# A convolution thread with a later mixing matmul, and its last four steps in the next loop body

### What does this kernel compute?

```python
def conv(x, f1_w, f1_b, f2_w, f2_b, v_w, v_b):        # twice
    x5 = x.reshape(B, 32, 16, 6, 6)
    patches = x5.reshape(B, 32, 16, 3, 2, 3, 2)
    m  = squeeze_excite(patches.mean(axis=(2, 4, 6)))  # relu of a sum over heads, then spread again
    mx = squeeze_excite(patches.max(axis=(2, 4, 6)))
    gate = sigmoid(upsample_3_to_6(m * v_w[0] + mx * v_w[1] + v_b[0]))
    return x5 * gate + x5
x = x + conv0(group_norm(x)); x = x + conv1(group_norm(x))
t = to_tokens(x)                                       # 128 samples x 36 tokens x 512
t = t + attention(layer_norm(t))                       # 16 heads of 32, q and k from Wq, Wk, masked
t = t + quantised_dense(layer_norm(t))                 # rows to 127 steps, ternary weights
t = t + grouped_attention(layer_norm(t))               # 32 query heads over 8 key heads, biases
t = t + w2 @ gelu(steps_of_0.1(w1 @ layer_norm(t)))    # 512 -> 2048 -> 512
x = from_tokens(t)
```

### Which lines change?

`MIX_AFTER` goes from 5 to 7: in each of the two convolutions the mixing matmul and VectorE's reading of it come two steps later in the conv thread, which has 45 steps in place of 41. The last four steps (`LATE_CONV`) of a group's conv thread are taken in the following loop body. One generator now runs through the conv threads of all loop bodies; `steady_conv` turns the first four C letters of a body into steps of the group before (left out in the first body) and the others into steps of the new one. The body behind the loop ("late") takes the last four steps. The letter strings of all engines are new, and SyncE stores the output of stage B ahead of the conv rows. No instruction's work changes. The new strings of `FIRST` for the other engines (about as long, with more C) are left out of the diff below.

```diff
--- before.py
+++ after.py
@@ -360,7 +360,8 @@
 
 
 
-        MIX_AFTER = 5
+        MIX_AFTER = 7
+        LATE_CONV = 4
         CONV_STEPS = 31 + 2 * MIX_AFTER
         SUM_AT = []
         for j in range(len(tiles)):
@@ -372,46 +373,46 @@
 
             return SUM_AT.index(u) if u in SUM_AT else None
         EARLY = (
-            'CCCCCCWCCCCCCCCWCCCCCCWCCCCCCCCWCCCCCWCCCCCCCC')
+            'CCCCCCWCCCCCCCCCCWCCCCCCWCCCCCCCCCWCCCCCCWCCCCCCCC')
         FIRST = {
             'pe': (
-                'WWACAWCCAWCCAWCACCCWCAWCCCACCAWCACACWCWCCCACACWAWCACWACCWCCC'
-                'CCWCWCCACCWACAWAAADADDDCACAADDDDDDAADDDDDADDDADADADDADADDDDD'
-                'DDAADDADDDDADDADDADAAA'),
+                'WWACAWCCAWCCAWCACCCWCCAWCCCCACCAWCACACWCWCCCACACWAWCCACWACCW'
+                'CCCCCCWCWCCACCWACAWAADDDDCCADADDDDDADAADDDDDDDADADDDDADDADDA'
+                'DDADDDADDAADDADDDDAADDADDADAAA'),

...
         LOOP = {
             'pe': (
-                'BBBBABBBABAABABABABABABABABABBABBABABBBAABABABABABABBABBACAA'
-                'BBBBCACABABACABACCBACCCACBCBCCBCCCBBCBACBCBCACCCCBCCCCABAACB'
-                'BCBCBCACBCCBCBCCCCBACBA'),
+                'BBBBABBBCABACABACBABCABABABABABABBABBABABBBAABABABABABABBABA'
+                'CBAABBBBCACABABACABACCBACCCACBCBCCBCCCBBCBACBCBACBCCCCCCACBA'
+                'ABCBCBCBCCABCCBCCBBCACACBCC'),
             'act': (
-                'BBBBABBBABAABABABABABABABABABBABBABABBBAABABABABABABBABBCAAB'
-                'BABBCCABBACCAABACACCCCCBCACCBCACBBBCBBCABCBCCCACCBCCCCBACAAC'
-                'BCCBBBCACBCBCBCCCCBACBA'),
+                'BBBBABBBABAABACBABCABACBABACBABABBABBABABBBAABABABABABABBABA'
+                'BAABBBBCCACABABACABACCBACCCACBCBCCBCCCBBCBACBCBACBCCCCCCACBC'
+                'ACCACCBBCBCBCCABCCCBCBCBAAB'),
             'dve': (
-                'BBBBABBBABBAABABABABABABABAABBABBABABBBAABABABABABABBBABCAAB'
-                'BBBABCACAABABCAACCCCCBCCACBCCACBCBBBCBACBCBCACBCCBCACACACCBC'
-                'BBBCACCBBCBCCCCBCCACCBA'),
+                'BBBBABBBCABACABACBABCABABABABABABBABBABABAABABBABBABABABBABA'
+                'CBAABBBBCACABABACABACCBACCCACBCBCCBCCCBBCBACBCBACBCCCCCCACBC'
+                'ACCACCBBCBCBCCABCCCBCBCBAAB'),
             'pool': (
-                'BBBBABBBABAABABABABABABABABABBABBABABBBAABABABABABABBABBCAAB'
-                'BABBCCABAABCCAABCACCCCCBCACCBCACBBBCBBCABCBCCCACCBCCCCBACAAC'
-                'BCCBBBCACBCBCBCCCCBACBA'),
+                'BBBBABBBABAABACBACABABCBABCABABABBABBABABBBAABABABABABABBABA'
+                'BAABBBBCCACABABACAACCABCCCABCCCCBCCBCBCACBBCBABCBCCCCACCCBAA'
+                'BCBCBCCBCBACBCCBCBBCACACBCC'),
         }
         BOTH = {e: x.replace('C', '') for e, x in LOOP.items()}
         STEPS_A = BOTH['pe'].count('A')
@@ -420,8 +421,18 @@
 
             for which in order:
                 next(threads[which])
-            for which in set(order):
+            for which in set(order) - {"S"}:
                 assert next(threads[which], None) is None, which
+
+        def steady_conv(order, early, rest):
+
+            kept = []
+            for which in order:
+                if which == "C":
+                    kept.append("S" if (early if kept.count("S") + kept.count("-") < LATE_CONV else rest) else "-")
+                else:
+                    kept.append(which)
+            return "".join(kept).replace("-", "")
 
         def conv_name(i):
             return i if isinstance(i, int) else "loop"
@@ -452,11 +463,13 @@
             begin("first", 0)
             run(FIRST[name], A=stage_a(0, True), W=w, C=conv(1, early[1]), D=conv(2, early[0]))
             begin("loop", 0)
+            convs = (None for i in range(3, NG) for _ in conv(i, steady))
             for i in range(NG - 3):
                 begin(f"both{i}", i)
-                run(LOOP[name], A=stage_a(i + 1, True), B=stage_b(i), C=conv(i + 3, steady))
+                run(steady_conv(LOOP[name], i > 0, True), A=stage_a(i + 1, True), B=stage_b(i), S=convs)
             begin("late", NG - 3)
-            run(BOTH[name], A=stage_a(NG - 2, True), B=stage_b(NG - 3))
+            run(steady_conv(LOOP[name], True, False), A=stage_a(NG - 2, True), B=stage_b(NG - 3), S=convs)
+            assert next(convs, 0) == 0
             begin("tail", NG - 2)
             run(BOTH[name], A=stage_a(NG - 1, False), B=stage_b(NG - 2))
             begin("end", NG - 1)
@@ -808,8 +821,8 @@
 
                     sp.wait_ge(pv_mm[2].sem, pv_mm[2].n(i + 1, GS))
                     conv_in(i + 3, steady)
+                    store(i)
                     conv_out(i + 3, steady)
-                    store(i)
                 sp.wait_ge(bk_ok[2].sem, bk_ok[2].n(NG - 2, GS))
                 sp.wait_ge(cout.sem, cout.n(NG - 1, 16))
                 load(NG - 1)
```

More of the change, by code:

```diff
@@ L374, in build @@
         EARLY = (
-            'CCCCCCWCCCCCCCCWCCCCCCWCCCCCCCCWCCCCCWCCCCCCCC')
+            'CCCCCCWCCCCCCCCCCWCCCCCCWCCCCCCCCCWCCCCCCWCCCCCCCC')
         FIRST = {
             'pe': (
-                'WWACAWCCAWCCAWCACCCWCAWCCCACCAWCACACWCWCCCACACWAWCACWACCWCCC'
-                'CCWCWCCACCWACAWAAADADDDCACAADDDDDDAADDDDDADDDADADADDADADDDDD'
-                'DDAADDADDDDADDADDADAAA'),
+                'WWACAWCCAWCCAWCACCCWCCAWCCCCACCAWCACACWCWCCCACACWAWCCACWACCW'
+                'CCCCCCWCWCCACCWACAWAADDDDCCADADDDDDADAADDDDDDDADADDDDADDADDA'
+                'DDADDDADDAADDADDDDAADDADDADAAA'),
             'act': (
-                'WACAWWCCAWCCAWCACCCWCAWCCCACCAWCCACAWCWCCCACACWAWCACWACCWCCC'
-                'CCWCWCCACCWACAWAAADADDDCACAADDDDDDAADDDDDADDDADADADDADADDDDD'
-                'DDAADDADDDDADDADDADAAA'),
+                'WWACAWCCAWCCAWCACCCWCCAWCCCCACCAWCACACWCWCCCACACWAWCCACWACCW'
+                'CCCCCCWCWCCACCWACAWAADDDDCCADADDDDDADAADDDDDDDADADDDDADDADDA'
+                'DDADDDADDAADDADDDDAADDADDADAAA'),
             'dve': (
-                'WACAWWCCAWCCAWCACCCWCAWCCCACCAWCACACWCWCCCACACWAWCACWACCWCCC'
-                'CCWCWCCACCWACAWAAADADDDCACAADDDDDDAADDDDDDDADADADADDADADDDDD'
-                'DDAADDADDDDADDADDADAAA'),
+                'WWACAWCCAWCCAWCACCCWCCAWCCCCACCAWCACACWCWCCCAWCACWACCACWACCW'
+                'CCCCCCWCWCCACCWACAWAADDDDCCADADDDDDADAADDDDDDDADADDDDADDADDA'
+                'DDADDDADDAADDADDDDAADDADDADAAA'),
             'pool': (
-                'WACAWWCCAWCCAWCACCCWCAWCCCACCAWCACACWCWCCCACACWAWCACWACCWCCC'
-                'CCWCWCCACCWACAWAAADADDDCACAADDDDDDAADDDDDADDDADADADDADADDDDD'
-                'DDAADDADDDDADDADDADAAA'),
+                'WWACAWCCAWCCAWCACCCWCCAWCCCCACCAWCACACWCWCCCACACWAAWCACCWCCW'
+                'CCCCCCWACWCCACACWAACWDDADDACCDDADDADADDDDDADDADDDDDDDADDADDA'
+                'DDADDDADDAADDADDDDAADDADDADAAA'),
             'sp': (
-                'WACAWWCCAWCCAWCACCCWCAWCCCACCAWCACACWCWCCCACACWAWCACWACCWCCC'
-                'CCWCWCCACCWACAWAAADADDDCACAADDDDDDAADDDDDADDDADADADDADADDDDD'
-                'DDAADDADDDDADDADDADAAA'),
+                'WWACAWCCAWCCAWCACCCWCCAWCCCCACCAWCACACWCWCCCACACWAWCCACWACCW'
+                'CCCCCCWCWCCACCWACAWAADDDDCCADADDDDDADAADDDDDDDADADDDDADDADDA'
+                'DDADDDADDAADDADDDDAADDADDADAAA'),
         }
```

### Where does the old version spend its time?

One profiled execution on the slowest core, in us unless ns is written; L12 is line 12 of the kernel. 1 busy time (PEld: TensorE's weight loads), 2 busy tenths in 40 slices (PEclk: granted clock), 3 DMA queues, 4 the chain that ended last, 5 costly groups with the idle time before them and its releaser, 6 DMA issues.

```text
span 2555.9 us, 54000 instructions
## 1 busy us (share of the span) xinstructions
PE 2275.5 (89%) x21540; PEld 1762.1 (69%) x21540; DVE 1834.8 (72%) x4601; ACT 1445.0 (57%) x3347; POOL 575.6 (23%) x931
## 2 busy tenths in 40 slices
PE   1557999999999999999999999999999999999988
PEld 0345777777777777777777777777777777776756
DVE  5776678767777876876787677777768767767654
ACT  3654655556565555656565565656556555655634
POOL 0111222222122222212222221222223122222202
PEclk9658898998999899898999989998998989999979
DMA  4310000000000000000000000000000000000000
GB/s 161 123 37 10 20 20 11 11 20 20 20 20 20 11 10 20 20 20 20 20 11 11 20 20 20 20 19 11 11 20 20 20 20 19 11 4 9 1 10 10
DMA packets 83114, 57.47 MB, mean 22 GB/s; under 512 B 67888, under 2 KB 67888, under 8 KB 80944
## 3 DMA queue, kind: packets, MB, share of 16 engines
q1 hardware_dynamic: 82864, 54.02, 7.5%
HBM read 35.14 MB, written 18.87 MB: 21 GB/s over the span
## 4 chain that ended last, share of the span: by engine, by line
PE 65%; DVE 23%; ACT 8%; issue 2%; DMA 1%; POOL 0%; SPq 0%; ACTq 0%; DVEq 0%; POOLq 0%
PE banks L500 39%; PE banks L584 3%; PE banks L553 3%; PE banks L568 3%; PE banks L595 3%; PE banks L599 3%; PE banks L511 3%; PE banks L652 2%; PE banks L574 2%; PE banks L545 2%; DVE qT_b L1374 2%; PE banks L520 2%; DVE ln_stats_a L1194 1%; DVE qT_b L1382 1%; ACT work_a L974 1%
## 5 line engine op out<-in xcount | busy, mean ns | idle before, releaser
L500 PE MATMUL banks<-region_b,hi_w 128*128 128x288 f16 x2048 | 400.9, 296 | 0.0
L900 POOL TENSOR_TENSOR region_b<-qT_b,region_b 128x288 f16<-128x288 f32 x256 | 195.5, 770 | 603.7 <-ACT region_b L1117 603.7
L500 PE MATMUL banks<-region_b,lo_w 128*128 128x288 f16 x1024 | 302.6, 296 | 0.0
L500 PE MATMUL banks<-xT_hi_b,hi_w 128*128 128x288 f16 x1024 | 297.9, 291 | 1.0 <-DVE xT_lo_b L1223 1.0
L500 PE MATMUL banks<-xT_lo_b,hi_w 128*128 128x288 f16 x1024 | 297.6, 291 | 0.0
L500 PE MATMUL banks<-xT_hi_b,lo_w 128*128 128x288 f16 x1024 | 297.0, 290 | 0.0
L500 PEld LDWEIGHTS banks<-region_b,hi_w 128*128 128x128 f16 x2048 | 208.1, 103 | 56.8
L1098 ACT ACTIVATE h_steps<-banks,descale 128x288 int16<-128x288 f32 x256 | 127.1, 496 | 139.2 <-PE banks L500 139.2
L1269 DVE TENSOR_REDUCE row_max_b<-banks 72x16 f32<-72x576 f32 x128 | 95.9, 749 | 137.8 <-PE banks L553 133.4
L838 POOL TENSOR_TENSOR work_a<-kvT_a,pair 128x288 f32<-128x288 f32 x128 | 88.8, 699 | 382.0 <-PE banks L584 225.3
L1111 ACT ACTIVATE qT_b<-qT_b 128x288 f32<-128x288 f32 x256 | 111.7, 436 | 105.4 <-DVE qT_b L1374 105.4
(11 more groups left out here) (296 smaller groups left out, 6544.9 us busy)
## 6 DMA issues: line engine op xcount, KB each, us to landing
kvT_a<-conv_out SPq DMA_DIRECT2D x64, 144.0 KB, 3.4
out_tokens<-region_b SPq DMA_DIRECT2D x16, 576.0 KB, 3.7
after_attention_a<-in_x SPq DMA_DIRECT2D x13, 576.0 KB, 3.7
conv_out<-after_attention_a SPq DMA_DIRECT2D x13, 576.0 KB, 2.9
region_b<-in_w SPq DMA_DIRECT2D x6, 1024.0 KB, 4.7
region_b<-in_q SPq DMA_DIRECT2D x2, 1024.0 KB, 5.2
lo_w<-in_o SPq DMA_DIRECT2D x2, 1024.0 KB, 9.3
lo_w<-in_w SPq DMA_DIRECT2D x2, 1024.0 KB, 4.8
```

The costliest lines, as they stand in the source:

```text
L500: r = mm(dst, wp[:, c, cols], xp[:, c, :], start=(c == 0 and k == 0), stop=(c == chunks - 1 and k == 2))
L900: pool.tensor_tensor(al[:, g, :], hs[:, g % FB, :], ah[:, g, :], ALU.subtract).then_inc(al_ok.sem, 1)
```

### How fast was the old version?

| | before |
|---|---|
| median of 3 runs | 2554.2 us (2553.57 to 2554.92) |
| the profiled execution's own time | 2557.64 us |
| its span | 2555.9 us |
| TensorE matmul busy | 2275.5 us (89%) |
| VectorE busy | 1834.8 us (72%) |
| ScalarE busy | 1445.0 us (57%) |
| GpSimd busy | 575.6 us (23%) |
| DMA | 57.47 MB, mean 22 GB/s |

### What happened to the run time?

Slower: a run takes 1.1% more time than it did.

The changed kernel takes 2584.41 us (median, 2582.03 to 2584.99) against 2554.58 us before: a ratio of 1.0109, 95% interval 1.0095 to 1.0123. It is slower by 30 us, or 1.1%.

What follows compares the result with a forecast made beforehand. The prediction took TensorE to bound the steady bodies and subtracted 28 us, most of a 31 us mixing wait, with no other term: 2554 - 28 = 2526 us, range 2498 to 2552.

Steps and rivals of the forecast that it cites:

- What sets the pace: Steady bodies: TensorE sets the pace, its matmuls busy for 141.19 us of a 150 us body, VectorE for 113.82.
- The mixing comes two steps later, so its wait of 2.4 us a body disappears: Conv mixing in steady bodies: TensorE's 2.4 us wait for GpSimd's features should vanish, 31 us over 13 bodies.
- the one term of the sum: Steady bodies: 28 us saved, most of the mixing wait's 31 us, as some might return elsewhere.
- The other waits stay as they are: TensorE's waits over twelve bodies, 28.2 us at the ternary product and 22.4 in the first attention, should stay about equal.
- The late steps could hold up the next attention: Start of next body: attention held up 3 us in each of 13 bodies, about 2562 us; slower had chance 0.12.
- The longer prologue: Prologue before the steady bodies: its longer threads were counted as zero time.

### Why was the prediction wrong?

**What sets the pace: right.** TensorE bounds the steady bodies. All kernels here differ by its idle time and by how much of its work runs at the lower clock: without the latter its work is 129 to 130 us a body in each, by estimate. In nine bodies VectorE was busy for only 984 to 1000 us of 1321 to 1358.

**"The mixing comes two steps later, so its wait of 2.4 us a body disappears": wrong, and this is the step that failed.** The wait grew to 7.1 us, so the one term of the sum, 28 us to be saved, turned into 30 us lost. Two steps of the conv thread are no time by themselves: in TensorE's new string they amount to one chunk of a product, 1.47 us. The prediction took as fixed when the features arrive (ScalarE squares the conv rows, VectorE makes the variance, GpSimd a power of it and a product) and never looked where the letters of the engines that make them had gone. ScalarE's new string takes the first convolution's squares behind stage A's normalised rows, and VectorE's takes the variance behind the row peak, which makes the variance 3.09 us later. And there it stands just ahead of VectorE's six long scalings and roundings of stage A's rows, beside which GpSimd's pow takes 2.44 us instead of 0.69; the product behind it takes 1.55 us instead of 0.20. Together the features come 6.2 us later for a matmul that comes 1.5 us later.

**The longer wait for the features is the main cause of the 30 us.** With VectorE's scalings alone moved behind the features, the changed kernel took 2554.57 us, 0.9981 of the kernel before: pow 0.69 us, wait 4.0 us. With the mixing alone moved behind two more chunks on TensorE, GpSimd as slow as ever, it took 2553.60 us, wait 4.2 us. And the two late orders, ScalarE's squares behind the normalised rows and VectorE's variance between row peak and scalings, put alone into the kernel before, made it 2579.05 us, 0.87% slower, with a mixing wait of 8.7 us. The steady bodies of that kernel took 150.19 us, exactly as in the changed one. Three microseconds less of that wait took 2.3 us off a body; over thirteen bodies that is 30 us, as much as the whole loss.

**"The other waits stay as they are": wrong in size, small in sum.** TensorE's wait of 2.4 us at the ternary product vanished. The longer mixing wait gives VectorE more time for its rows, and its scalings also stand sooner in the new string; which of the two does it was not tried alone. In the first attention 2.0 us became 3.4 us: VectorE's string takes stage B's layer norm two attention steps later, and GpSimd, whose order there had not moved, stood 4.4 us at the pow for it, ahead of the keys that TensorE needed. The lines of GpSimd there, in the changed kernel:

```profile
1032.86 0.67 POOL L851 TENSOR_TENSOR work_a<-kvT_a,pair 128x288 f32<-128x288 f32 x1 [1.10 <-PE banks L597]
1037.93 0.84 POOL L839 TENSOR_TENSOR ln_rstd_b<-ln_var_b,pool_constants 96x3 f32<-96x3 f32 x1 [4.40 <-DVE ln_var_b L1216]
1038.75 0.66 POOL L851 TENSOR_TENSOR work_a<-kvT_a,half 128x288 f32<-128x288 f32 x1
```

With VectorE's old order put back there alone, the 3.4 us became 2.0 again and the time was 2580.41 us, 1.0086 of the kernel before: not the main cause. It does count on top of another edit: with the squares and the variance put ahead as well, the kernel took 2538.24 us, and 2590.62 us with these alone. Per body that is 2.3 us less idle and 1.8 us less busy time, nearly all of it by less work at the lower clock.

**"The late steps could hold up the next attention", the way named to a slower time: not what happened.** It was priced at 3 us a body and 2562 us. The changed kernel's list of waits has no entry of TensorE for the store or the last conv pass in the steady bodies, and the store lands in 2.9 us as before. With ScalarE's and VectorE's orders put back at the statistics and in the first attention, and the late steps and the longer thread kept, the kernel took 2538.24 us, so these cost no 30 us. The longer prologue, counted as zero, cost 0.7 us up to the first ternary product.

**A wait saved is not a time saved.** The forecast counted 2.4 us of idle time as 2.4 us of time. Between the two kernels idle time grew by 4.96 us a body and the body by 1.88, as 3.08 us of busy time went: 13.7 us of a body's work ran at 1.2 GHz in place of 19.8. With the squares and the variance put ahead again alone, idle fell by 1.05 us and busy time rose by 1.74, and the kernel took 2590.62 us; with the attention's order put back alone, by 2.30 and 2.37. Both together gave 3.4 us a body. The trace shows how a wait acts on the clock. Four stretches of 5 us of the changed kernel around the 7.1 us wait, which lasts from 1086.31 to 1093.40 us (columns: stretch, its length, busy time of PE, PEld, DVE, ACT and POOL, granted clock, DMA share, GB/s):

```profile
1083.89:1088.89 5.00, 2.42 (x20) 1.69 (x18) 4.31 (x12) 4.97 (x11) 0.87 (x1) 1.00 0.00 0
1088.89:1093.89 5.00, 0.49 (x3) 0.49 (x4) 4.33 (x13) 2.36 (x7) 4.78 (x4) 0.70 0.00 0
1093.89:1098.89 5.00, 5.00 (x27) 3.35 (x28) 4.18 (x12) 3.36 (x9) 3.28 (x5) 0.62 0.02 5
1098.89:1103.89 5.00, 5.00 (x47) 4.21 (x46) 2.92 (x14) 0.26 (x1) 0.75 (x2) 1.00 0.00 0
```

The granted clock is 1.00 (2.4 GHz) into the wait, falls to 1.2 GHz in it, at 1090.9 us, and is still there for part of the work behind it, up to 1097.7 us: 27 matmuls in 5 us, then 47. The Trainium skill, "TensorE: Matmul & The Clock Gate", section "What's actually happening", says that the throttled state is the default and that activity releases it; these rows agree. How the stretches at 1.2 GHz fall in each kernel could be read but not forecast, and which of them the two edits together avoid stays open.

### What carries over to other kernels?

When each engine has an order of its own, a step's place is known only against the steps that feed it. Before a consumer is called "later", take one anchor in the trace and count, from there, where the consumer and every producer in its chain stand in the new orders. Look in the trace at what VectorE runs beside a short instruction of GpSimd that a matmul waits for: six scalings and roundings in a row made a pow three and a half times as long, batch-norm statistics of the same size didn't. And move a wait before deleting it: two more chunks of other work in front of the mixing won back 3 us of wait and 2.3 us of each body, while making its input sooner alone handed the wait to the ternary product.

### What did the runs show of the hardware?

GpSimd's pow on 128x2 numbers of `after_attention_a` took 0.69 to 0.70 us in all 26 cases of the kernel before, and in the changed one 2.44 us in the first conv layer and 0.69 in the second. Moving VectorE's scalings (96x512 float32, three of scaling in 1.27 us and three of rounding in 1.08 us) away set it back to 0.69 us; putting them beside it in the kernel before made it 2.36 us. What else ran beside a pow, in the kernel before:

```profile
1070.37 2.59 POOL L826 TENSOR_TENSOR ln_rstd_a<-ln_var_a,pool_constants 96x3 f32<-96x3 f32 x1 [1.28 <-DVE ln_var_a L1203]
1101.36 0.69 POOL L915 TENSOR_TENSOR after_attention_a<-after_attention_a,pool_constants 128x2 f32<-128x2 f32 x1 [10.87 <-DVE after_attention_a L1509]
...
1101.23 1.88 DVE L1194 BATCH_NORM_STATS2 ln_stats_a<-tokens_a 96x6 f32<-96x512 f32 x3
```

Batch-norm statistics of 96x512 left it at 0.69 us, so the length of VectorE's run alone is not what counts. Three short feed-forward steps also left it at 0.69 us. But the pow of stage A's layer norm (96x3) took 2.59 us beside six such steps and two small ones, and 1.59 us in the changed kernel beside three and two, where that of stage B (96x3 too) took 0.84 us beside reductions; so these steps aren't harmless everywhere. The Trainium skill, "GPSIMD Engine Reference", section "Key points", says that GpSimd shares its SBUF interfaces with VectorE and contends with VectorE instructions in a 2-port mode or with two SBUF inputs. That pow is slowed agrees; which of the two forms the scalings are, no run here shows. The feed-forward steps, two of three with two inputs from SBUF, left the conv's pow at 0.69 us and stood beside the 2.59 us of the other.

The product behind pow took 0.20, 0.67 or 1.55 us. The scalings had ended when it began (1091.05 and 1091.47 us in the changed kernel); beside it ran feed-forward steps, all the way to its end at 1093.02 us. In the kernel before with the two late orders VectorE ran out of them at 1091.84 us, and the product ended at 1091.88, after 0.67 us. That its length hangs on them fits these two traces, but no run moved them, and with the scalings moved away 0.20 us was enough beside such a step.
